# The attention's loop over 32 batches written out as straight-line code

## What was changed

The helper that orders the batches calls the body with a constant for each of the 32 batches, on all five engines. Each body is unchanged; TensorE's branch on the flag stays in it. All waits and addresses in the 28 batches that were in the loop become constants.

```diff
         def over_batches(eng, body):
 
-            body(0, 0)
-            body(1, 1)
-            with eng.Fori(1, B // 2 - 1) as i:
-                body(2 * i, 0)
-                body(2 * i + 1, 1)
-            body(B - 2, 0)
-            body(B - 1, 1)
+            for b in range(B):
+                body(b, b % 2)
```

## What the kernel has to compute

```python
# B, L, H = 32, 100, 256; S = 1444 context rows; KVH, GROUPS, HD = 8, 4, 8
x = rwkv_layer(x, ctx, ...)
q = (x @ Wq + bq).reshape(B, L, KVH, GROUPS, HD).transpose(0, 2, 3, 1, 4)
k = (ctx @ Wk + bk).reshape(B, S, KVH, HD).transpose(0, 2, 1, 3)
v = (ctx @ Wv + bv).reshape(B, S, KVH, HD).transpose(0, 2, 1, 3)
scores = einsum('bkgld,bksd->bkgls', q, k) / sqrt(HD) + mask[:, :, None, :, :]
attn = softmax(scores, axis=-1)
out = einsum('bkgls,bksd->bkgld', attn, v).transpose(0, 3, 1, 2, 4).reshape(B, L, H)
x = out @ Wo + bo + x
return layer_norm(x) * gamma + beta
```

## The kernel as it stood

| | |
|---|---|
| Time, median of 3 (lowest, highest) | 3421.2 us (3418.21, 3424.97) |
| Profiled execution: own time, span | 3444.45 us, 3442.8 us |
| Busy: PE, PEld, DVE, ACT, POOL | 75%, 24%, 64%, 47%, 35% |
| Mean granted TensorE clock | 0.828 |
| Chain that ended last | PE 48%, issue 11%, ACT 9%, DMA 7% |
| Instruction fetch queues (q8, q14) | 3.77 MB in 230 packets, 1.93 MB in 236 packets |

### One profiled run, no edit

One profiled execution on the slowest core, in us unless ns is written; L12 is line 12 of the kernel. 1 busy time (PEld: TensorE's weight loads), 2 busy tenths in 40 slices (PEclk: granted clock), 3 DMA queues, 4 the chain that ended last, 5 costly groups with the idle time before them and its releaser, 6 DMA issues.

```text
span 3442.8 us, 65429 instructions
## 1 busy us (share of the span) xinstructions
PE 2586.0 (75%) x15488; PEld 834.8 (24%) x15488; DVE 2187.7 (64%) x5977; ACT 1618.4 (47%) x3787; POOL 1207.1 (35%) x1161
## 2 busy tenths in 40 slices
PE   5767776528888787777877787877787878777787
PEld 2333333311222222222222222222222222222211
DVE  4888888647666566665655565656565666665650
ACT  1222322101655555555555555555555555555554
POOL 3322223053333333333434343434333433333320
PEclk8887887766988888888888888989888889898975
DMA  4254554164433344334334443433343334343410
GB/s 128 60 89 73 93 78 71 27 133 119 117 115 111 108 111 114 106 107 112 111 114 124 114 118 108 111 107 113 109 107 107 114 110 118 110 114 107 106 33 5
DMA packets 197512, 347.07 MB, mean 101 GB/s; under 512 B 99576, under 2 KB 126186, under 8 KB 194870
## 3 DMA queue, kind: packets, MB, share of 16 engines
q1 hardware_dynamic: 152128, 195.05, 23.1%
q0 software_dynamic: 42224, 140.54, 14.8%
q10 hardware_dynamic: 2694, 5.78, 0.5%
HBM read 257.70 MB, written 83.55 MB: 99 GB/s over the span
## 4 chain that ended last, share of the span: by engine, by line
PE 48%; issue 11%; ACT 9%; DMA 7%; DVE 2%; ACTq 1%; POOL 1%; POOLq 0%; DVEq 0%; SPq 0%
PE ps_o L1266 17%; PE ps_b L1252 12%; ACT probs L1430 9%; PE ps_m L1172 7%; DMA ctx_t<-in_ctx_t 6%; PE ps_a L1203 6%; PE ps_a L1199 2%; PE ps_m L1219 1%; PE ps_m L1231 1%; PE ps_m L1183 1%; ACTq L85 1%; PE ps_m L1240 1%; PE ps_m L1226 0%; DMA k_blocks<-kp 0%; DVE masked L1468 0%
## 5 line engine op out<-in xcount | busy, mean ns | idle before, releaser
L1468 DVE CUSTOM_DVE_ANT_0 masked<-ps_a,mask 128x482 bf16<-128x482 f32 (+1 forms) x2496 | 1537.6, 655 | 988.7 <-PE ps_a L1203 964.4
L1430 ACT ACTIVATE probs<-ps_b 128x400 f32<-128x400 f32 (+1 forms) x3072 | 1310.7, 510 | 655.9 <-PE ps_b L1252 648.8
L1252 PE MATMUL ps_b<-qst,kst 51*128 51x400 bf16 x3072 | 842.3, 363 | 424.5 <-ACT probs L1430 232.8
L1203 PE MATMUL ps_a<-kst,qst 48*128 48x482 bf16 (+1 forms) x2304 | 782.6, 407 | 66.2 <-issue 32.0
L1266 PE MATMUL ps_o<-probs,v 128*9 128x400 f32 x6144 | 729.4, 551 | 0.0
L1252 PEld LDWEIGHTS ps_b<-qst,kst 51*128 51x128 bf16 x3072 | 219.5, 96 | 1112.9 <-ACT probs L1430 803.6
L949 POOL CAST max<-rowmax 128x13 bf16<-128x13 f32 x64 | 12.6, 197 | 900.7 <-DVE rowmax L1476 900.7
L1172 PE MATMUL ps_m<-ctx_t,wkv 128*128 128x482 f32 x360 | 264.6, 827 | 83.6 <-DMA ctx_t<-in_ctx_t 83.6
L1379 ACT ACTIVATE kvt<-ps_m,bkv 128x482 f32<-128x482 f32 (+1 forms) x90 | 59.6, 662 | 429.2 <-PE ps_m L1172 429.2
L1203 PEld LDWEIGHTS ps_a<-kst,qst 48*128 48x128 bf16 x2304 | 184.2, 96 | 303.8 <-DVE mx L1468 196.0
L1468 DVE DVE_READ_ACCUMULATOR2_ANT mx<- 128x1 f32 x2496 | 207.1, 83 | 0.0
(11 more groups left out here) (164 smaller groups left out, 2521.5 us busy)
## 6 DMA issues: line engine op xcount, KB each, us to landing
ctx_t<-in_ctx_t POOLq DMA_DIRECT2D x31, 1444.0 KB, 7.2
k_blocks<-kp SPq DMA_DIRECT2D x192, 180.5 KB
kst<-k_blocks SPq DMA_DIRECT2D x128, 270.8 KB
mask<-mp_dram SPq DMA_DIRECT2D x96, 287.7 KB
mp_dram<-mp SPq DMA_DIRECT2D x32, 846.1 KB
vb<-v_dram SPq DMA_DIRECT2D x128, 200.0 KB, 4.5
mask<-in_mask POOLq DMA_DIRECT2D x32, 722.0 KB, 21.9
mask<-in_mask POOLq DMA_DIRECT2D x32, 564.1 KB, 7.7
```

What stands on the lines that cost most here:

```text
L1203: mm = nc.tensor.matmul(dst, qst[i][rows, u % 2, t * P:(t + 1) * P], kst[i][rows, u % 2, s0:s0 + n], start=True, stop=True)
L1252: mm = nc.tensor.matmul(dst[:, 0:QC], kst[i][side, u % 2, keys], qst[i][side, u % 2, :], start=True, stop=not masked, skip_group_check=True)
L1430: nc.scalar.activation(probs[s % 2][0:rows, u, :], ps_b[0:rows, (HK * s + k) % RING, 0:QC], ACT.Exp)\
L1468: nc.vector.tensor_tensor_reduce(masked[:, step % RING, 0:n], ps_a[:, step % RING, 0:n], mask[mpar][:, t, s0:s0 + n], 1.0, -3e38, ALU.add, ...
```

## Measured

Change in run time: -3.6%.

| | before | after |
|---|---|---|
| Time, median (lowest, highest) | 3419.7 us (3416.72, 3424.97), 4 runs | 3297.04 us (3292.65, 3301.52), 4 runs |
| Profiled execution: own time, span | 3444.45 us, 3442.8 us | 3294.53 us, 3292.7 us |
| Mean granted TensorE clock, profiled execution | 0.828 | 0.850 |

The ratio is 0.964, 95% interval 0.962 to 0.9659: 122.7 us less. The two profiled executions differ by more, 149.9 us. The kernel before scatters: its executions beside the experiments, on two chips, ran from 3389.5 to 3441.4 us at mean clocks of 0.831 to 0.845, most of the longer ones at the lower clocks (two more, at 3451 and 3452 us, count as slow and enter no ratio).

What follows compares the result with a forecast made beforehand. No engine is full; TensorE and ScalarE alternating, plus TensorE's issue stretch and context wait at each batch's head, bound a batch. Savings of 57 + 45 + 25 = 127 us, all on the path, gave 3294 us, range 3262 to 3340.

Steps and rivals of the forecast that it cites:

- its own sample: Batch 1, already straight-line, takes 76.6 us against 82.0 us per loop batch; 28 batches like it would save 151 us.
- The back edge: TensorE's issue stretch at a batch's head: the loop's jump back adds 4.1 us, 14 times, 57 us.
- Register-valued waits: Step-5 transposes to batch end: 42.93 us in batch 1, 44.55 in a loop batch; 1.6 us x 28 = 45 us.
- The first steps: Start of a batch, around the context wait: the other 49 us, half counted as batch 1 may be lucky, 25 us.
- The clock in the first steps: Low TensorE clock around the context wait, named with the other 49 us; no separate size.
- The way to the slower side: Straight-line code fetched anew: 8.4 us jumps in all 28 batches, no wait gain, 3478 us; slower by over 0.2%: 0.03.

## Review

### Why the prediction was right

The time fell by 122.7 us, from 3419.7 to 3297.04; 127 us were forecast. The main cause is that the jump back in TensorE's loop (its back edge), which every pass but the last takes, lay on the path, 4.2 us thirteen times, and that TensorE and ScalarE worked out semaphore values with register instructions, 1.6 us in each of 28 batches. Together that is 55 + 45 = 100 us. The third part, 23 us, lies in the first steps of a batch.

- **The kernel held its own sample.** The prediction took batch 1, which had been straight-line from the start, 76.6 us, against 82.0 us for a loop batch. The 28 batches now take 76.66 us on average in the profiled execution. Reading the new time off that batch was the strong step: 28 times the difference is 151 us, and the two profiled executions differ by 149.9.
- **The back edge, 57 us.** The prediction counted 4.1 us of TensorE's idle time for the jump back, 14 times. The gap at the head of an even batch, the first of a pass, was 8.19 us on average, of an odd one 4.27: 3.92 x 14 = 55 us. The jump is taken only 13 times in 14 passes, and it costs 4.2 us: the first even batch, entered without it, has a gap of 4.66 us, the other 13 have 8.47 on average. With four batches per pass, seven jumps back fewer, the kernel took 25 us less (14 to 37). With TensorE's program alone written out the long gaps went, the four other engines still in their loops, and the kernel took 73 us less (51 to 95). With 14 loops of one pass each, in which the loop's instructions run and nothing jumps back, every gap was about 4 us and the kernel took 3299.4 us: it is the jump back that costs. How the price hangs on its length was not tried.
- **Register-valued waits, 45 us.** The prediction took 1.6 us a batch for them. From the step-5 transposes (TensorE's first transposes of its output in a batch) to the batch's end 44.63 us became 43.04: 1.59 x 28 = 45 us. The prediction did not say whose. With TensorE written out alone it is 43.83, with ScalarE alone 43.71, with both 43.00; with the 14 one-pass loops, whose waits are constants, 43.03. The two engines hand over to each other all through the batch, and each one's register instructions stand between its waits; where in a hand-over they cost was not taken apart.
- **The first steps, 25 us, half of what batch 1 suggested.** The prediction left 49 us to the part of a batch up to the step-5 transposes, and counted half because one sample may be lucky. The profiles have 50 us there: 0.32 x 28 = 9 us in the gaps that remain, 12 us before the context projection (10.90 to 10.47), 29 us behind it (20.23 to 19.20). So batch 1 was not lucky. The timed medians leave 122.7 - 100 = 23 us, because the profiled execution of the kernel before, from which the loop batches were read, was 25 us above that kernel's median. That half came out right is luck: the reason given for it was not the one that held.
- **The clock in the first steps**, which the prediction named, is where much of this piece lies. In the kernel before, the part from the context projection to the transposes takes over 20 us in 16 of the 28 batches, 21.2 us on average at a granted clock of 0.75, and 19.0 us at 0.87 in the others; after, it is 20.7 us at 0.76 in 8 batches and 18.6 at 0.89 in the others. Eight late batches fewer by 2.2 us are 18 of the 29 us. Ahead of the projection the granted clock is 0.50 before and 0.58 after. The kernel before by itself scatters by 50 us with its clock. That the fewer late batches are owed to the change and not to chance is likely (7 in the kernel with one-pass loops, 13 to 17 in the four kernels where all or some engines kept the loop) but was not isolated.
- **What the prediction left out:** the loops of VectorE, GpSimd and SyncE. With TensorE and ScalarE written out the kernel took 3319.5 us, 22 us more than with all five. GpSimd issued the context load 2.15 us after the row maxima and not 1.88, and from its issue to the projection it took 8.03 us and not 7.30. The size is uncertain by about its own amount.
- **The way to the slower side** was that fresh code would have to be fetched at a jump's price, which would have given 8.4 us gaps in all batches and 3478 us. Fetch went down, from 230 to 178 packets on the queue whose count follows TensorE's code, and the gap of the batches that had 4.27 us became 3.9, not 8.

On what a jump costs, the Trainium skill has two statements. Its page "Runtime: NRT & Kernel Launch", section "Instruction fetch mechanics", says that a taken branch to code outside the two blocks at hand has to wait for a fetch before the engine goes on. This trace agrees: 4.2 us for the loop's back edge over two batches, next to nothing for loops of one pass, whose branches do not go back, and two 16 KB packets less for each jump over the other version of a batch that was taken out. Its page "Advanced Engine Details and Errata", section "Control Flow Timing", gives 51 ns for a jump and 108 ns for a compare-and-branch; here a jump over the other version of a batch cost TensorE 3.95 us, and the measurement decides.

One more thing that the experiments showed about this kernel: the 3.95 us gaps that are left are worth little. With the branch on the flag left out of the straight-line kernel they were gone, and only 40 us of 32 x 3.95 = 126 went (33 by the ratios). In the 28 batches the 3.95 us were used up in full: the context load took 10.0 us from issue to projection and not 7.3, and the part behind it ran at a granted clock of 0.77 and not 0.85, 1.5 us longer. A reading that fits is that the context load then shares the DMA engines with the last load that SyncE sends for the next half (`kst`). In the kernels in which that load went out 2.9 us or more ahead of the context load on average, the context load took 7.2 to 7.4 us; with TensorE alone written out, 1.65 us ahead, 7.7; with TensorE and ScalarE, 1.4 us ahead, 8.0; without the branch, 1.2 us behind it, 10.0. No run moved that load by itself, so this is not shown.

### What to carry to other kernels

When a loop has some of its passes peeled off, the peeled pass is a measurement of the unrolled loop: compare it with a pass in the loop, stretch by stretch, before anything else. Then ask whether the execution that both were read from was a typical one: here it was 25 us longer than the median. A loop's price has two parts that show in different places, a gap at the pass's head on the engine that is on the path (here 4.2 us), and a little in the passes themselves where engines that hand over to each other take semaphore values from a register (here 2% of a batch, from two engines). A gap that all passes have is worth its length only if what follows does not grow by it: here the transfer behind it took 2.6 us longer and the matmuls behind that 1.5 us, at a lower clock.

### What the hardware showed that was not expected

- Writing out two engines' programs adds up in the stretch from the step-5 transposes to a batch's end: 0.80 us (TensorE) and 0.92 us (ScalarE) a batch apart, 1.63 us together.
- A taken jump over code on TensorE took 3.5 to 4.4 us in the straight-line kernel, once 6.9, a back edge followed by that jump 8 to 9 us. Without the jump there was no gap that the trace shows, and reading the flag into a register did not show either.
- The instruction packets of one queue fell mostly with TensorE's program (q8: 230 to 178 with TensorE alone written out, 224 with ScalarE alone), those of the other with the rest (q14: 236 and 188): writing a loop out moved fewer bytes of code, not more.
- Where no transfer was waited for, a missing gap gave more than its length: from the end of batch 29 to the step-5 transposes of batch 30 it took 16.0 us at a granted clock of 1.00 without the flag's branch, and 26.0 us at 0.58 in the straight-line kernel, of which the gap is 3.6 us. In the other six kernels with the branch it was 21.4 to 27.1 us. One execution of each.
